# Limits of a count table tested in another way, and block regions cut at another tile

### What does this kernel compute?

```python
# layer 0 (layer 1 needs the same sum over col)
edge_aggr = zeros.at[row].add(edge_attr).at[col].add(edge_attr)
h = relu(concat([x, edge_aggr], 1) @ W1 + b1)
x = x + h @ W2 + b2
...
# layer 2, twice: out[i] = sum over edges (j -> i) of dinv[i] * dinv[j] * (x @ W)[j]
msg = norm[:, None] * h[src]
out = segment_sum(msg, dst, num_segments=n_nodes)
```

### Which lines change?

The middle region is taken to tile 272, with as many slots as before (155), and the late region then holds 144 tiles in 155 slots, where it had 160 in 181. The reads of the middle region start two pairs later. ScalarE tests 7 blocks at the end of placement and 15 in `sum_blocks`; VectorE tests the last three by one comparison each that also sums its result.

```diff
-TILES_MID = 256
+TILES_MID = 272
 def cap_mid(b):
-    return 7 if 7 <= b < 15 else 6 if b < NB - 1 else 3
+    return 7 if 8 <= b < 16 else 6 if b < NB - 1 else 3
 def base_mid(b):
-    return TILES_HERE + 6 * b + min(max(b - 7, 0), 8)
+    return TILES_HERE + 6 * b + min(max(b - 8, 0), 8)
 def cap1(b):
-    return 7 if b < 15 else 8 if b < NB - 1 else 4
+    return 6 if b < 16 else 7 if b < NB - 1 else 3
 def base1(b):
-    return LATE_AT + 7 * b + max(b - 15, 0)
+    return LATE_AT + 6 * b + max(b - 16, 0)
-CHECKED_AT_END, CHECKED_BY_ACT = 5, 18
+CHECKED_AT_END, CHECKED_BY_ACT = 7, 22
...
-read_pairs = {(78 + r * 68 // wide_reads if r < wide_reads else 148 + (r - wide_reads) * 52 // NB): r ...}
+read_pairs = {(78 + r * 68 // wide_reads if r < wide_reads else 150 + (r - wide_reads) * 52 // NB): r ...}
...
                     dve.wait_ge(taken.h, taken.at(PAIRS))
-                    words = between[:, :, :].bitcast(I32)
-                    dve.memset(high_bits.bitcast(F32), HIGH_BITS)
-                    for n, b in enumerate(range(CHECKED_BY_ACT, NB)):
-                        if n >= 2:
-                            dve.wait_ge(vec.h, vec.at(3 + n - 2))
-                        dve.tensor_tensor(any_of[:, n % 2, :], any_of[:, n % 2, :] if n >= 2 else words[:, b - 1, :], words[:, b, :], ALU.bitwise_or).then_inc(vec.h, 1)
-                    done = 2 + NB - CHECKED_BY_ACT
-                    dve.wait_ge(vec.h, vec.at(done))
-                    dve.tensor_tensor(any_of[:, 0, :], any_of[:, 0, :], any_of[:, 1, :], ALU.bitwise_or).then_inc(vec.h, 1)
-                    dve.wait_ge(vec.h, vec.at(done + 1))
-                    dve.tensor_tensor(any_of[:, 1, :], any_of[:, 0, :], high_bits, ALU.bitwise_and).then_inc(vec.h, 1)
-                    dve.wait_ge(vec.h, vec.at(done + 2))
-                    dve.tensor_scalar(any_of[:, 0, :], any_of[:, 1, :], 0.0, 0.0, ALU.not_equal, ALU.add, accum_out=excess[:, CHECKED_BY_ACT:CHECKED_BY_ACT + 1]).then_inc(vec.h, 1)
+                    for b in range(CHECKED_BY_ACT, NB):
+                        dve.tensor_scalar(over_limit[:, b - CHECKED_BY_ACT, :], between[:, b, :], LIMIT, 0.0, ALU.is_gt, ALU.add, accum_out=excess[:, b:b + 1])
                     dve.wait_ge(loaded.h, loaded.at(16 * 23))
                     for b in range(NB):
                         dve.bn_stats(stats[:, b, :], x_nm[:, b, :])
...
                         if r == 42:
                             dve.wait_ge(checked.h, checked.at(CHECKED_BY_ACT - CHECKED_AT_END))
-                            dve.tensor_reduce(odd[:, 2:3], excess[:, 0:CHECKED_BY_ACT + 1], AX.X, ALU.add).then_inc(late.h, 1)
+                            dve.tensor_reduce(odd[:, 2:3], excess[:, 0:NB], AX.X, ALU.add).then_inc(late.h, 1)
```

More of the change, by code:

```diff
@@ L120 @@
 HOTS_AFTER, SUM_AFTER, TAKE_AFTER = 2, 4, 5
-CHECKED_AT_END, CHECKED_BY_ACT = 5, 18
-HIGH_BITS = float(np.array([0xF0F0F0F0], np.uint32).view(np.float32)[0])
+CHECKED_AT_END, CHECKED_BY_ACT = 7, 22
 SUM_BANKS = 7
@@ L441, in build @@
         bits_space = Space(n_flat, F32)
-        any_of = bits_space.take([P, 2, NP // 4], I32)
-        high_bits = bits_space.take([P, NP // 4], I32)
+        over_limit = bits_space.take([P, NB - CHECKED_BY_ACT, NP], U8)
         odd = sb("odd", [P, 6])
@@ L581, in _ @@
                 dve.tensor_scalar(past_step[:, 0, :], nodes, -4.0, 0.0, ALU.add, ALU.max)
-                dve.tensor_scalar(past_step[:, 1, :], nodes, -7.0, 0.0, ALU.add, ALU.max)
-                dve.tensor_scalar(past_step[:, 2, :], nodes, -15.0, 0.0, ALU.add, ALU.max)
+                dve.tensor_scalar(past_step[:, 1, :], nodes, -8.0, 0.0, ALU.add, ALU.max)
+                dve.tensor_scalar(past_step[:, 2, :], nodes, -16.0, 0.0, ALU.add, ALU.max)
                 dve.tensor_scalar(base_rows[:, 0, :], nodes, 12.0 * P, None, ALU.mult)
                 dve.tensor_scalar(base_rows[:, 1, :], nodes, 6.0 * P, float(TILES_HERE * P), ALU.mult, ALU.add)
-                dve.tensor_scalar(base_rows[:, 2, :], nodes, 7.0 * P, float(LATE_AT * P), ALU.mult, ALU.add)
+                dve.tensor_scalar(base_rows[:, 2, :], nodes, 6.0 * P, float(LATE_AT * P), ALU.mult, ALU.add)
                 dve.tensor_scalar(part_high[:, :], part[:, :], float(P), None, ALU.add).then_inc(steps_made.h, 1)
@@ L888, in place_and_count @@
             last_early = {read[0]: r for r, read in enumerate(early_reads)}
-            read_pairs = {(78 + r * 68 // wide_reads if r < wide_reads else 148 + (r - wide_reads) * 52 // NB): r for r in range(len(early_reads))}
+            read_pairs = {(78 + r * 68 // wide_reads if r < wide_reads else 150 + (r - wide_reads) * 52 // NB): r for r in range(len(early_reads))}
             assert len(read_pairs) == len(early_reads)
@@ L939, in _ @@
                         if g == ROWG + 3:
-                            zero_ends(base_mid(0), 7, cap_mid(0), TAIL_LATE)
-                            zero_ends(base_mid(7), 8, cap_mid(7), TAIL_MID)
+                            zero_ends(base_mid(0), 8, cap_mid(0), TAIL_LATE)
+                            zero_ends(base_mid(8), 8, cap_mid(8), TAIL_MID)
                         if g == ROWG + 6:
-                            zero_ends(base_mid(15), 9, cap_mid(15), TAIL_LATE)
+                            zero_ends(base_mid(16), 8, cap_mid(16), TAIL_LATE)
                             zero_ends(base_mid(NB - 1), 1, cap_mid(NB - 1), TAIL_LATE)
                         if g == ROWG + 9:
-                            zero_ends(base1(0), 15, cap1(0), TAIL_LATE)
+                            zero_ends(base1(0), 16, cap1(0), TAIL_LATE)
                         if g == ROWG + 12:
-                            zero_ends(base1(15), 9, cap1(15), TAIL_LATE)
+                            zero_ends(base1(16), 8, cap1(16), TAIL_LATE)
                             zero_ends(base1(NB - 1), 1, cap1(NB - 1), TAIL_LATE)
@@ L1170, in _ @@
                             dve.tensor_scalar(upper1[:, NB - 1:NB], base_rows[:, 2, NB - 1:NB], float(cap1(NB - 1) * P), None, ALU.add)
-                            dve.tensor_scalar(lower_mid[:, 0:7], base_rows[:, 1, 1:8], -float(TAIL_LATE * P), None, ALU.add)
-                            dve.tensor_scalar(lower_mid[:, 7:15], base_rows[:, 1, 8:16], -float(TAIL_MID * P), None, ALU.add)
-                            dve.tensor_scalar(lower_mid[:, 15:NB - 1], base_rows[:, 1, 16:NB], -float(TAIL_LATE * P), None, ALU.add)
+                            dve.tensor_scalar(lower_mid[:, 0:8], base_rows[:, 1, 1:9], -float(TAIL_LATE * P), None, ALU.add)
+                            dve.tensor_scalar(lower_mid[:, 8:16], base_rows[:, 1, 9:17], -float(TAIL_MID * P), None, ALU.add)
+                            dve.tensor_scalar(lower_mid[:, 16:NB - 1], base_rows[:, 1, 17:NB], -float(TAIL_LATE * P), None, ALU.add)
                             dve.tensor_scalar(lower_mid[:, NB - 1:NB], base_rows[:, 1, NB - 1:NB], float((cap_mid(NB - 1) - TAIL_LATE) * P), None, ALU.add)
@@ L1289, in place_and_count @@
             loaded.passed(16 * 23)
-            vec.passed(2 + NB - CHECKED_BY_ACT + 3)
+            vec.passed(2)
         place_and_count()
```

### What did one profiled run look like?

One profiled execution on the slowest core, in us unless ns is written; L12 is line 12 of the kernel. 1 busy time (PEld: TensorE's weight loads), 2 busy tenths in 40 slices (PEclk: granted clock), 3 DMA queues, 4 the chain that ended last, 5 costly groups with the idle time before them and its releaser, 6 DMA issues. The chain is left out here.

```text
span 1217.3 us, 31714 instructions
## 1 busy us (share of the span) xinstructions
PE 1082.0 (89%) x9437; PEld 929.8 (76%) x9438; DVE 896.9 (74%) x3152; ACT 619.7 (51%) x1779; POOL 691.5 (57%) x713
## 2 busy tenths in 40 slices
PE   6999886999999999935886899977699999999996
PEld 3666553888887888833864699966699999999996
DVE  6899776678777789895766855358377777777775
ACT  8666544888988789775732311004133333333332
POOL 4777777777777777782000000003677777777773
PEclk9999988899999999976997899998799999999998
DMA  7675334565665666544873000005978888888862
GB/s 240 194 204 156 106 107 120 161 161 154 160 155 155 187 186 201 165 136 136 244 39 108 1 2 2 2 15 158 254 191 230 229 223 227 226 240 229 225 166 55
DMA packets 173638, 187.13 MB, mean 154 GB/s; under 512 B 43794, under 2 KB 133503, under 8 KB 173207
## 3 DMA queue, kind: packets, MB, share of 16 engines
q1 hardware_dynamic: 139136, 136.09, 42.5%
q0 software_dynamic: 22400, 46.35, 12.5%
q10 hardware_dynamic: 11928, 2.62, 1.1%
HBM read 140.40 MB, written 42.64 MB: 150 GB/s over the span
## 5 line engine op out<-in xcount | busy, mean ns | idle before, releaser
L983 POOL DMA_INDIRECT rows_by_block<-h_t,mean_bc x312 | 310.0, 994 | 105.5 <-issue 83.5
L2624 POOL DMA_INDIRECT between<-p_table,src_g x284 | 273.1, 961 | 107.3 <-issue 82.8
L1114 DVE TENSOR_TENSOR between<-between,acc 128x600 f32 x208 | 161.3, 776 | 50.0 <-PE acc L1268 37.9
L473 PE MATMUL acc<-ones_b 128*128 128x128 bf16 (+1 forms) x895 | 148.3, 290 | 51.0 <-PEq L913 32.9
L1257 PE MATMUL acc<-n_nm 128*128 128x384 bf16 (+1 forms) x832 | 143.3, 295 | 32.6 <-issue 20.6
L2782 ACT ACTIVATE between<-acc 128x128 f32<-128x128 f32 x138 | 38.2, 277 | 225.9 <-PE acc L2890 199.0
L2615 POOL MEMSET agg_sum<- 128x3200 f32 x1 | 2.8, 2765 | 260.8 <-POOLq L2190 260.8
L1078 DVE TENSOR_SCALAR n_nm<-iota_w,agg_sum 128x600 bf16<-128x600 f16 x416 | 142.9, 384 | 0.0
L1002 ACT ACTIVATE away<-iota_b,agg_sum 128x128 bf16<-128x128 bf16 x416 | 140.9, 385 | 0.0
L1257 PEld LDWEIGHTS acc<-n_nm 128*128 128x128 bf16 x832 | 72.7, 98 | 79.9 <-issue 28.9
L473 PEld LDWEIGHTS acc<-ones_b 128*128 128x128 bf16 x895 | 68.8, 99 | 74.2 <-issue 59.0
(11 more groups left out here) (299 smaller groups left out, 2635.2 us busy)
## 6 DMA issues: line engine op xcount, KB each, us to landing
h_t<-in_edge_rows SPq DMA_DIRECT2D x78, 260.0 KB, 3.2
between<-in_edge_columns SPq DMA_DIRECT2D x35, 512.0 KB
between<-in_dst SPq DMA_DIRECT2D x35, 288.0 KB
held<-rows_by_block SPq DMA_DIRECT2D x69, 130.0 KB
h_t<-rows_by_block SPq DMA_DIRECT2D x34, 260.0 KB, 3.4
by_dst<-q_whole_table SPq DMA_DIRECT2D x138, 64.0 KB
x_nm<-rows_by_block SPq DMA_DIRECT2D x30, 260.0 KB
agg_sum<-in_edge_rows SPq DMA_DIRECT2D x26, 260.0 KB
```

Source lines behind the costliest of these rows:

```text
L473: pe.matmul(acc[:, bank * BANK + skip:(bank + 1) * BANK].rearrange("p (a n) -> p a n", n=P), ones_b[:, :], ones_b[:, :].rearrange("p (a n) ...
L983: pool.indirect_dma_start(rows_by_block, bass.IndirectOffsetOnAxis(ap=place_in_table[:, t:t + 1], axis=0), row_group(g)[:, j, :], None).th ...
L1114: dve.tensor_tensor(between[:, :, bass.ds(first, W)], between[:, :, bass.ds(first, W)], acc[:, o:o + NB * WS].rearrange("p (b w) -> p b w" ...
L2624: pool.indirect_dma_start(got[:, q, j * D:(j + 1) * D], None, p_table, bass.IndirectOffsetOnAxis(ap=src_g[:, n * G + j:n * G + j + 1], axi ...
```

### What were the times without the change?

| what | value |
|---|---|
| time, median of 3 runs | 1219.9 us (1217.43 to 1222.04) |
| the profiled execution | 1219.15 us, span 1217.3 us |
| busy: TensorE, VectorE, ScalarE, GpSimd | 1082.0, 896.9, 619.7, 691.5 us |
| granted TensorE clock, mean | 0.945 of full speed |
| barrier from placement to `sum_blocks` opens | 561.7 us |

### Faster or slower?

New time over old: 0.9906, so faster.

The changed kernel took 1210.01 us, the median of 6 runs (1205.23 to 1212.55); the kernel before took 1220.08 us beside it (1217.43 to 1222.04). The ratio is 0.9906 with a 95% interval of 0.988 to 0.9932: about 10 us faster, outside the range that was given. The ratios in this document are the recorded ones, with their intervals; they are not quotients of the medians, so a gain read from a ratio can differ by one or two us from one read from two medians. The profiled execution of the changed kernel took 1212.55 us, the slowest of its six, so its span shows less of the gain than the medians do.

What follows compares the result with a forecast made beforehand. GpSimd was taken to bound the end of placement, which gives nothing; in the late sums most of TensorE's 6.4 us goes to waiting for ScalarE, leaving about 2.5 us: 1217.4 us, 8 times in 10 between 1213.5 and 1221.

Steps and rivals of the forecast that it cites:

- GpSimd bounds the end of placement: End of placement: the last scatter begins at 556.16 us; only after it and six loads can the next stage open, 561.73.
- This stage gives and costs nothing: End of placement: added tests, VectorE's three sums and reads about 5 us later all stay within idle time, no change.
- a slower case: End of placement: loads moved 5 us nearer stop GpSimd again, adding 6.7 us, about 1224 us; chance of slower 0.05.
- More tests on ScalarE at the end of placement cost nothing: End of placement: two more tests, about 2 x 3.09 us, fit into ScalarE's 15.93 us of idle time.
- The late sums give 2.5 us: Late sums: about half a microsecond earlier at read 42 and 2 us less in the last six reads.
- The wait was forecast: Late sums, read 42: VectorE comes near 603 us and stands some 5 us for ScalarE's 15 tests, ending about 608.1.
- the 6.4 us that TensorE saves: Late sums: 181 slots become 155, so 52 fewer matmul records at 0.123 us each, 6.4 us, mostly lost waiting for ScalarE.
- The sum: Whole kernel: end of placement nothing, late sums about 2.5 us off the end, giving 1217.4 us.

### Why was the prediction wrong?

The main cause of the gain is that VectorE no longer runs operations with two SBUF operands while GpSimd scatters. In the kernel before, nine OR and AND steps of 128x800 words stood against two scatters, which took 7.61 and 1.75 us for the usual 0.96: 7.4 us, at the end of the placement stage, which GpSimd bounds. In the changed kernel with the old chain of ORs put back the barrier behind that stage opened at 563.78 us; with the nine steps turned into compares that read one operand each, and nothing else altered, at 556.26 us. The medians of these two were 1219.77 and 1215.60 us. The new tests alone, with the old regions, brought the median from 1221.33 to 1215.04 us (recorded ratio 0.9939), the old chain with one operand to each step to 1217.95. So these three comparisons show 3.4 to 6.3 us of the 10 in the time itself.

- **GpSimd bounds the end of placement: right.** In all eight profiles the barrier opened 4.6 to 4.7 us after the last scatter had ended.
- **"This stage gives and costs nothing", said of the end of placement: the step that failed.** The prediction priced the chain by VectorE's own time, found ten steps and three sums about equally long, and called both hidden in VectorE's idle time. It asked whether VectorE would be late, not what VectorE did to the engine that was last. What it put at nothing cost 7.4 us in two scatters, and without it the barrier opened 7.52 us earlier in the pair above. The 7.61 us scatter was among the rows it quoted; it put it down to the loads and used it for a slower case. In the kernel before, the long scatter ran from 531.05 to 538.66 us and the two-operand steps from 531.50 to 539.87; the loads of x and the weights, issued from 518.93 us on, had run for twelve microseconds beside scatters of 0.95 to 1.00 us. To lay the timeline of VectorE beside that of GpSimd would have shown it.
- **The page that states it.** The Trainium skill, page "SBUF — State Buffer", section "Who interferes with whom", says that a VectorE instruction with two SBUF inputs contends with a GpSimd instruction that reads SBUF, and that one with at most one SBUF input, outside the 2-port modes, does not. This trace agrees: 7.61 us beside the OR steps, 0.96 us beside the one-operand sums of 3.47 us. The same section infers that `tensor_tensor` doesn't hold up descriptor generation; here an indirect scatter, which takes its row numbers from SBUF, was held up, so the measurement decides for these.
- **More tests on ScalarE at the end of placement cost nothing: right, by little.** It waited 1.49 us at the barrier with seven tests, 15.93 with five and the long scatter. A test takes 3.09 us, so by these rows an eighth test would have ended behind everything else.
- **The late sums give 2.5 us: nearly right in size, for a reason that was half right.** In this stage, behind the barrier, VectorE makes a mask for each of 49 reads and waits at read 42 for ScalarE's last test. The prediction took 0.5 us off up to read 42 and 2 us behind it; measured were 0.6 (46.9 to 46.3 us behind the barrier) and 1.4 (7.81 to 6.41 us from there to the last product). The wait was forecast and came: 15 tests ended at 603.8 us, and VectorE stood for 1.61 us. But the prediction held that without it read 42 would come 5 us sooner, out of the 6.4 us that TensorE saves. It would not: with three of the tests left out the wait was gone and read 42 came 46.5 us behind the barrier. The row of TensorE was the wrong one to price this by, since TensorE waits for masks: VectorE had only 3.3 us less of masks to make, and 1.6 of that went into the wait for ScalarE. With that wait gone, the waits for loads were 9.8 us instead of 7.8. The regions alone, with 26 slots less and 13 tests in this stage, gave 1219.96 us against 1221.33 (ratio 0.9994, 0.9981 to 1.0007), with 11.7 us of waits for loads in its profile (the slowest of its ten runs) for 8.0 in the kernel before. There are still 49 reads. The DMA view of 40 us of this stage, in the kernel before and then in the changed one, has the sizes and the median time from issue to landing:

```profile
h_t<-rows_by_block SPq DMA_DIRECT2D x25, 260.0 KB, 3.4
```

```profile
h_t<-rows_by_block SPq DMA_DIRECT2D x20, 260.0 KB, 3.1
h_t<-rows_by_block SPq DMA_DIRECT2D x13, 130.0 KB, 3.1
```

  A load of half the size takes nearly as long as a full one: 3.1 and 3.1 us here, 3.1 and 3.4 over the whole stage of the changed kernel, 2.6 and 3.1 in the kernel with the new regions alone. That the number of reads is the limit is argued from this and not shown; a kernel with fewer reads wasn't run. A rival wasn't tried either: the loads go into six buffers, and SyncE waited 25.9 us (29.7 before) for TensorE to free one, so more buffers might shorten the waits too.
- **The sum.** The forecast gain of 2.5 us lacked the 7.4 us of the two scatters; with them it would have been 9.9 us, by 10 measured. That closeness is partly luck. By the recorded ratios the kernel before gained 3.5 us with its chain turned to one operand, 7.4 us with the new tests and 0.7 us with the new regions; the changed kernel with a one-operand chain stands at 0.9939 for 0.9906, and the intervals of the two overlap, so no cause is shown for what lies between 7.4 us and the whole gain. And the time from the barrier to the end differs by more than 9 us among the eight profiles (650.6 to 660.1 us). Why the chain with one operand alone kept in the median only half of the 6.66 us that its barrier came earlier is open.

### What carries over to other kernels?

Where GpSimd makes the indirect DMAs that bound a stage, look at what VectorE runs beside them: here steps of 0.99 us with two operands in SBUF stopped them for their whole length, and a step of 3.47 us with one operand did not. Before a cost on an idle engine is called hidden, lay its timeline beside that of the engine that ends last, and ask of every instruction that is several times its usual length what ran just then. Price a stage by the engine that the others wait for: here TensorE had 5.6 us less to do and the stage became 2.0 us shorter. And smaller loads alone help little in a stage that waits for them, when a load of 130 KB takes 2.6 to 3.1 us and one of 260 KB 3.1 to 3.4.

### What did the runs show of the hardware that was not expected?

By the times, the scatter isn't merely slowed beside the two-operand steps: it stands, and the first gap lets it go. The seven ORs follow each other without a gap, since each waits only for the step two before it. Behind them, from 537.82 to 537.86 us, VectorE waits for the last OR; the scatter ended 0.84 us behind that gap, at 538.66, while the next two-operand step ran. The second scatter ended 0.84 us behind the end of the last two-operand step. The changed kernel with the chain put back shows the same: the ORs ended at 541.16, the scatter at 542.00. Whether a gap after every step would spare most of the stall was not tried.

Behind the late sums the dense stage writes 6,400 factors of 4 bytes (25 KB) to DRAM and must read them back before its second layer. The write is issued with line L1866 (L1853 after) and landed when L1868 (L1855) is issued. In the kernel before, after, and before with the one-operand chain:

```profile
620.92 0.38 SPq L1866 DMA_DIRECT2D factor_dram<-factors  x1
...
642.58 0.33 SPq L1868 DMA_DIRECT2D mean_bc<-factor_dram  x1
```

```profile
614.87 0.38 SPq L1853 DMA_DIRECT2D factor_dram<-factors  x1
...
634.63 0.33 SPq L1855 DMA_DIRECT2D mean_bc<-factor_dram  x1
```

```profile
614.54 0.38 SPq L1866 DMA_DIRECT2D factor_dram<-factors  x1
...
638.84 0.33 SPq L1868 DMA_DIRECT2D mean_bc<-factor_dram  x1
```

It took 21.7, 19.8 and 24.3 us, and 25.1 us in the changed kernel with the one-operand chain, with the same code. TensorE then stands idle for 8.7 us (after) to 14.4 us (changed, one-operand chain) before its next work. So part of what the profiles differ by behind the barrier lies here; whether it is chance, or follows from what the kernel did before, was not tried.
